# Negated maxima on semaphores of their own, later MLP pieces, and a last block whose first twelve heads GpSimd scales

## The edit

Four things change together.

- The transposes of the negated maxima get semaphores of their own, `neg_filled` and `neg_free`, and leave `ORDER`. A piece no longer waits until the parts of an earlier transpose have been read, and a transpose no longer waits for earlier pieces.
- The pieces of the first three blocks begin at tile 9 instead of 7, those that run in the last block at tile 8 instead of 7. The tables' later entries move by one entry, and the last pieces stand one or two tiles later.
- In the last step SP runs `spread_inverses` for twelve heads in place of `move_inverses`, and GpSimd multiplies. The tables, the matrix `spread`, `rden` and both `last_broadcast` functions go.
- The first-half products of the last block's MLP are put in another order: three of the four stand ahead of the last `times_v`.

```diff
-SLOTS = [(0, 7), (0, 9), (0, 11), *((g, kt) for g in (1, 2) for kt in range(1, KT - 1, 2)), (3, 1)]
-LAST_SLOTS = [*((0, kt) for kt in (7, 8, 9, 11, 12)), *((1, kt) for kt in (1, 2, 3, 4, 5, 6, 7, 8, 9, 11, 12))]
-SPREAD_UNITS = list(zip(SLOTS, PIECES)) + [((3, 7), "tr0"), ((3, 9), "tr1"), ((3, 11), "lg")]
-EARLY_UNITS = list(zip(LAST_SLOTS, PIECES)) + [((2, 4), "tr0"), ((2, 5), "tr1"), ((2, 6), "lg")]
-SPREAD_STATS, EARLY_STATS = [(2, 6), (3, 2)], [(1, 8), (2, 0)]
+SLOTS = [(0, 9), (0, 11), *((g, kt) for g in (1, 2) for kt in range(1, KT - 1, 2)), (3, 1), (3, 3)]
+LAST_SLOTS = [*((0, kt) for kt in (8, 9, 11, 12)), *((1, kt) for kt in (1, 2, 3, 4, 5, 6, 7, 8, 9, 11, 12)), (2, 0)]
+SPREAD_UNITS = list(zip(SLOTS, PIECES)) + [((3, 9), "tr0"), ((3, 11), "tr1"), ((3, 12), "lg")]
+EARLY_UNITS = list(zip(LAST_SLOTS, PIECES)) + [((2, 5), "tr0"), ((2, 6), "tr1"), ((2, 7), "lg")]
+SPREAD_STATS, EARLY_STATS = [(2, 8), (3, 4)], [(1, 9), (2, 1)]
...
-    order = [("neg", 0)]
+    order = []
     for n in range(STEPS):
-        order += [("neg", n + 1) if u == "neg" else (u, n // NG - 1) for _, u in plan(n)]
-    order += [(u, NB - 1) for u in BC_UNITS + MLP_UNITS + LN_UNITS]
+        order += [(u, n // NG - 1) for _, u in plan(n) if u != "neg"]
+    order += [(u, NB - 1) for u in MLP_UNITS + LN_UNITS]
...
             def spread_inverses(b):
+                heads = H if b.n0 < STEPS - 1 else H - HG
                 wait(sp, den_inverted, b.block(1))
                 wait(sp, att_scaled, b.block(scale=2))
-                sp.dma_start(inv_scr.rearrange("h (c n) -> (h c) n", n=64), den_inv[:, :]).then_inc(inv_stored, 16)
+                sp.dma_start(inv_scr.rearrange("h (c n) -> (h c) n", n=64)[0:heads * QB // 64, :],
+                             den_inv[0:heads * QB // 64, :]).then_inc(inv_stored, 16)
                 sp.wait_ge(inv_stored, b.block(1, 16))
...
                 if s.n0 == STEPS - 1:
-                    move_inverses(s)
+                    spread_inverses(s)
...
             for b in range(NB - 1):
                 scale_attention(b)
                 router_norm(b)
+            scale_attention(NB - 1)
...
                     wait(dve, neg_high, s.count(1, 1))
                     dve.tensor_tensor(out=neg_parts[:, 1, :], in0=neg_bank(s)[0:HG * QT, 0:128], in1=neg_parts[:, 0, :],
-                                      op=ALU.subtract).then_inc(spare_free, 1)
+                                      op=ALU.subtract).then_inc(neg_free, 1)
...
                     bank_turn(("neg", s.n0))
-                    wait(pe, spare_free, s.use("neg"))
...
-                    if s.n0 == STEPS - 1 and kt in LAST_BC_AT:
-                        last_broadcast(LAST_BC_AT[kt])
...
             last, past = Step(STEPS - 1), Step(STEPS)
-            times_v(last, KT - 1)
...
-            last_w1(0, 0)
+            for m in (0, 2, 3):
+                last_w1(m, 0)
+            times_v(last, KT - 1)
+            last_w1(1, 0)
             turn_heads()
-            last_w1(1, 0)
             turn_heads_back()
-            last_w1(2, 0)
-            last_w1(3, 0)
```

More of the change, by code:

```diff
@@ L59 @@
 ONES_ROWS = 36
-LATE_LOADS = 9
+LATE_LOADS = 8
 CH = C // 2
@@ L1343, in bank_turn @@
                     pe.wait_ge(a_free, before + 1)
+                elif before is not None and before[0] == "neg":
+                    pe.wait_ge(neg_free, before[1] + 1)
                 elif before is not None:
@@ L1385, in unit @@
                 wait(pe, spare_free, b.use(name if s.n0 < STEPS else first_of(name)))
-                if name.startswith("bc"):
-                    if name == "bc0":
-                        pe.wait_ge(rden_ready, 16)
-                    last = pe.matmul(ps_m[:, :], spread[:, int(name[2]), :], rden[:, :], start=True, stop=True)
-                elif name.startswith("w1_"):
+                if name.startswith("w1_"):
                     m, n = int(name[3]), int(name[4])
@@ L1419, in unit @@
                 last.then_inc(spare_filled, 1)
-            def last_broadcast(k):
-                b, rows = Step(STEPS - 1), 128 if k == 0 else HG * DH
-                wait(pe, spare_free, b.use(f"bc{k}"))
-                if k == 0:
-                    pe.wait_ge(rden_ready, 16)
-                pe.matmul(ps_m[0:rows, :], spread[:, k, 0:rows], rden[:, :],
-                          start=True, stop=True).then_inc(spare_filled, 1)
             def last_w1(m, k):
                 if (m, k) == (0, 0):
-                    wait(pe, spare_free, Step(STEPS - 1).use("w1_0"))
+                    pe.wait_ge(att_scaled, 2 * NB)
+                    pe.wait_ge(spare_free, Step(STEPS - 1).use("w1_0"))
+                if k == 0 and m >= 2:
+                    pe.wait_ge(exp_done, (STEPS - 1) * TILES + HG * (KT - 1))
                 product = pe.matmul(tail_banks[m], w1_sb[:, k, m * 128:(m + 1) * 128], att_t[:, k, :],
```

70 lines of the change are left out of this document (21 added, 49 removed).

## What the kernel has to compute

```python
q = (x @ Wq + bq).reshape(B, N, 16, 16); k = (y @ Wk + bk)...; v = (y @ Wv + bv)...
attn = softmax(einsum('bnhd,bmhd->bhnm', q, k) / sqrt(16))
out = einsum('bhnm,bmhd->bnhd', attn, v).reshape(B, N, 256)
h = relu(out @ W1 + b1)                 # 256 -> 512
x = x + tanh(g_xattn[0]) * (h @ W2 + b2)
# router on layernorm(x): logits (2048 x 16), softmax over the 2048 tokens,
# each of 16 experts takes its 64 best tokens, three 256x256 layers, weighted scatter-add
x = x + tanh(g_ffn[0]) * ffn(layernorm(x))
```

## Where the time went without the edit

| what | value |
|---|---|
| three runs | 834.42, 840.57, 838.55 us; median 838.55 |
| profiled execution | 835.39 us, span 833.6 us |
| busy: PE, DVE, ACT, POOL | 727.0, 606.8, 519.4, 105.2 us |
| mean granted TensorE clock | 0.928 of full speed |
| steps 1, 2, 3 (no MLP pieces) | 33.88, 33.87 and 33.90 us each |
| steps 4 to 7 (first block with pieces) | 42.17, 39.35, 38.29, 36.87 us |
| step 15 | 28.12 us |

### One profiled run, no edit

How to read it: one execution, slowest core, us unless ns; L and a number is a source line. 1 busy time by engine, 2 the same in 40 slices (tenths; PEclk the granted TensorE clock), 3 DMA queues, 4 the chain that set the end, 5 groups by cost and what they waited for, 6 DMA issues and landing times.

```text
span 833.6 us, 12245 instructions
## 1 busy us (share of the span) xinstructions
PE 727.0 (87%) x4486; PEld 320.9 (39%) x4486; DVE 606.8 (73%) x1174; ACT 519.4 (62%) x1033; POOL 105.2 (13%) x112
## 2 busy tenths in 40 slices
PE   7999859999998999999889999999799998955950
PEld 4734323333333343443333344333344432344530
DVE  3266849999998787989868889889578876456320
ACT  3434248878887686778767867788576789530210
POOL 0221240000001000002010000200100200162561
PEclk9977869999999899999989999999999999987995
DMA  6688720000101010100120010102010360592235
GB/s 159 208 132 262 179 86 2 26 7 21 28 2 53 2 27 2 27 7 22 30 77 27 1 28 1 27 2 83 24 27 1 100 205 13 170 287 80 44 31 107
DMA packets 42711, 54.58 MB, mean 65 GB/s; under 512 B 7066, under 2 KB 33835, under 8 KB 42268
## 3 DMA queue, kind: packets, MB, share of 16 engines
q1 hardware_dynamic: 38988, 47.71, 20.4%
q0 software_dynamic: 2576, 5.25, 3.4%
q10 hardware_dynamic: 1088, 0.85, 0.4%
HBM read 35.10 MB, written 18.21 MB: 64 GB/s over the span
## 4 chain that ended last, share of the span: by engine, by line
PE 75%; DMA 7%; DVE 6%; ACT 5%; issue 3%; SPq 1%; POOL 1%; ACTq 0%; POOLq 0%
PE ps_v L1462 23%; PE ps_a L1358 14%; PE ps_s L1477 14%; PE ps_s L1311 4%; PE ps_a L1395 3%; PE ps_a L1400 3%; PE ps_s L1619 3%; DVE cmax L1054 2%; PE ps_a L1363 2%; ACT region L956 2%; DMA split_own<-inv_scr 2%; PE ps_s L1334 1%; PE ps_s L1299 1%; DMA inv_scr<-den_inv 1%; ACT split_own L956 1%
## 5 line engine op out<-in xcount | busy, mean ns | idle before, releaser
L1054 DVE TENSOR_REDUCE cmax<-ps_a 128x1 f32<-128x512 f32 x768 | 483.7, 683 | 110.0 <-PE ps_a L1358 106.3
L956 ACT ACTIVATE region<-ps_s 128x512 f32<-128x512 f32 (+1 forms) x543 | 289.7, 601 | 98.5 <-PE ps_s L1477 80.0
L1477 PE MATMUL ps_s<-rows 50*128 50x512 f32 (+1 forms) x807 | 293.4, 452 | 20.3 <-ACT region L956 14.9
L1358 PE MATMUL ps_a<-rows 48*128 48x512 f32 x768 | 277.4, 459 | 4.0 <-DVE cmax L1054 3.2
L1477 PEld LDWEIGHTS ps_s<-rows 50*128 50x128 f32 (+1 forms) x807 | 130.8, 185 | 134.1 <-ACT region L956 86.3
L1358 PEld LDWEIGHTS ps_a<-rows 48*128 48x128 f32 x768 | 125.7, 193 | 137.1 <-DVE cmax L1054 108.6
L956 ACT ACTIVATE split_own<-ps_s 128x512 f32<-128x512 f32 (+1 forms) x264 | 142.5, 601 | 41.8 <-PE ps_s L1477 40.5
L1462 PE MATMUL ps_v<-region 128*17 128x512 f32 (+1 forms) x1112 | 150.7, 614 | 2.6 <-ACT region L956 1.8
L1462 PE MATMUL ps_v<-split_own,region 128*17 128x512 f32 (+1 forms) x552 | 74.4, 611 | 1.0 <-ACT split_own L956 1.0
L1395 PE MATMUL ps_a<-xn_t,w_sb 128*128 128x256 f32 x96 | 29.7, 436 | 12.8 <-POOL xn_t L761 8.6
L1299 PE MATMUL ps_s<-zeros 128*128 128x256 f32 x96 | 26.8, 444 | 16.0 <-DVE finalists L1213 14.1
(11 more groups left out here) (156 smaller groups left out, 514.0 us busy)
## 6 DMA issues: line engine op xcount, KB each, us to landing
region<-in_ew SPq DMA_DIRECT2D x10, 1024.0 KB, 11.0
rows<-q_scr SPq DMA_DIRECT2D x32, 128.0 KB, 2.8
rows<-k_scr SPq DMA_DIRECT2D x6, 400.5 KB, 10.3
rows<-q_scr SPq DMA_DIRECT2D x32, 64.0 KB, 2.8
odd_sum<-zeros SPq DMA_DIRECT2D x1, 2048.0 KB, 12.0
out<-x SPq DMA_DIRECT2D x4, 512.0 KB, 6.1
out<-odd_sum POOLq DMA_DIRECT2D x1, 2048.0 KB, 13.3
att_raw<-pv_raw SPq DMA_DIRECT2D x60, 32.0 KB, 2.0
```

Of the source, the lines that this page charges most:

```text
L956: act.activation(probs(s, kt)[0:keys, h, :], score_bank(s, j)[0:keys, :], ACT.Exp, scale=SCALE).then_inc(exp_done, 1)
L1054: dve.reduce_max(into[:, h % 2, h // 2, t, c:c + 1], bank, AX.X).then_inc(a_free, 1)
L1358: last = pe.matmul(bank, scores_of(q_rows[s.g][rows, h // 2, t * 128:(t + 1) * 128]), scores_of(k_rows[s.g][rows, h // 2, c * 512:(c + 1) ...
L1477: pe.matmul(score_bank(s, j)[0:keys, :], scores_of(k_rows[s.g][rows, h // 2, kt * 128:kt * 128 + keys]), scores_of(q_rows[s.g][rows, h // ...
```

## Forecast, written ahead of the run

TensorE was taken to bound the kernel, standing still for GpSimd's scaling and VectorE's maxima. From 835.4 us, -7.9 - 7.0 - 10.0 - 4.8 + 2.6 = -27.1 gave 808.3, stated as 809 us; range 800 to 821.

## Timing with the edit

Run time went down by 3.1%.

Four runs of the changed kernel gave 807.04 to 814.18 us, median 808.67, and four of the kernel before 829.13 to 840.57, median 836.48. The ratio is **0.9689, with a 95% interval of 0.9603 to 0.9774**. The forecast was 809. The profiled execution took 807.96 us (span 806.2, mean clock 0.942) against 835.39 (span 833.6, 0.928): 27.4 us in both readings. I account for the spans.

What follows compares the result with a forecast made beforehand.

Steps and rivals of the forecast that it cites:

- First pieces later, waits: Steps 4 to 14: TensorE's three waits for GpSimd's scaling, 8.6 us, shrink to 0.7 us by later pieces: -7.9 us.
- Maxima semaphores, waits: Tile 11, steps 4 to 14: ten 1.43 us waits for VectorE's negated-maxima parts shrink to 0.43 us: -10.0 us.
- Slow stretches: Stretches at 1.2 GHz disappear: -7.0 us behind first pieces in steps 4, 8, 12; -4.8 us behind maxima waits.
- the count by waits: Four of the ten maxima waits were each charged one slow stretch, 1.2 us apiece, 4.8 us together.
- Steps 4 to 7 at 36, 37 or 38, 37 and 36 us: Forecast step lengths in the middle blocks of the changed profile, at a clock of 1.00.
- The last step: Step 15 to second-half products: broadcasts save 1.5 us, late early ranking adds 1.4, a slow stretch 1.2: net +2.6 us.
- The DMA's order: SP's queue, step 15: candidates land behind the inverses' spreads; early ranking starts at 706.6, not 704.2, adding 2.4 us.
- starts 4 us later: Sign in step 15: an early ranking 4 us later, rather than 6, would mean the candidates overtook the spreads.
- (1): Steps 4 to 14: the remaining 0.43 us waits still lower TensorE's clock; 813 to 821 us, chance 0.12.
- (2): Tile 11's pieces: the bank's turn, not the semaphore, holds them; 10.0 + 4.8 us stay, 823 us, chance 0.07.
- (3): Blocks' first pieces still wait because GpSimd's scaling comes later; 7.9 + 7.0 us stay, 823 us, chance 0.04.
- (4): VectorE sets the pace of steps with pieces; nothing gained to step 14, slower at 838 to 841.5 us, chance 0.02.

## Review

### Why the prediction was right, and where it was not

The total came out within 0.4 us, with a sum of -27.1 against -27.4 in the profile. That closeness is in part luck. The two kinds of wait went as forecast, but the maxima's term was too large, the slow stretches were charged to single waits and priced too low, and the last step came out of other parts than forecast; the errors have opposite signs. The shares below are estimates worked out from the traces named with them.

- **First pieces later, waits: -7.9.** Right in mechanism and nearly in size. All three waits are gone; the 0.7 us that I left in the third block is gone too. Block 1 with semaphores alone takes 149.13 us in its four steps, with both edits 146.85, all at a clock of 1.00: 2.28 us for a wait that is 2.67 us there, or 0.85 us for 1 us of wait. For the 8.6 us of before that makes **-7.3**.
- **Maxima semaphores, waits: -10.0.** The price of a wait was mis-sized. What stays is 0.34 us instead of 0.43, but 1.09 us of wait are worth 0.7, so the term measures some **-6.8**. The mistake was to take a wait that vanishes for time that vanishes.
- **Slow stretches: -7.0 - 4.8 = -11.8.** What is left of 28.9 when 7.3 and 6.8 are taken off is **-14.8**; it is a remainder, not a measurement. The price of one was too low: step 4 before, 42.17 us, less the 38.67 of the semaphores alone is 3.5, of which 0.8 is the wait for the maxima; 2.7 us remain, and 0.2 more if the first wait, 0.28 us longer there, is allowed for. I had 2.4 to 3.4 for it, and took nearer the lower end. And the stretches do not belong to single waits: each edit alone takes most of the seven away (three are left with the semaphores, one with the later pieces, two of these at a new place), so the two gains, 13.7 and 20.5 us over steps 4 to 14, add up to more than the 28.9 of both. The step that failed here is the count by waits: with the later pieces alone, none of the four that I had charged to the maxima is left.
- **Steps 4 to 7 at 36, 37 or 38, 37 and 36 us.** Measured 35.39, 37.00, 37.16, 37.30. Step 7 has one piece more than before (262 records for 254), which step 4 gave up; the forecast missed the one and with it the other.
- **The last step: +2.6.** Measured +1.25, and out of other parts than the forecast's. Its 1.2 us for a slow stretch before the turn back: TensorE stood 0.81 us there and the clock stayed. A slow stretch came at the start of the step instead, and its 2.26 us of ScalarE's waits took the place of the broadcasts' 1.49. The early ranking came 4.4 us later against step 15's start, not 6.4: the store landed in 1.84 us instead of the 3.67 of step 4, and the load took 1.7 instead of 2.5. It decided nothing, because the three products, which I had put partly in time when TensorE waits, held the last `times_v` by 2.0 us and VectorE stood 2.03 us for the turned heads. Only the 2.6 us from there to the second half were right (693.21 to 695.75).
- **The DMA's order.** Right, but the test that I gave for it was not: "starts 4 us later" was to mean that the candidates overtook the spreads. It started 3.8 us later against its wait (9.01 for 5.18), and they did not overtake: 4.1 us for the store behind the spreads, 2.3 in front of them, and the store landed at 674.2, when GpSimd had begun on the spread inverses (674.07). The Trainium skill, "DMA: Bandwidth & Descriptors", section on queues, rings and completion order, says that each DMA engine takes a queue's descriptors in ring order; these two landings agree.
- **Rivals.** (1) No step from 4 to 14 reads below 1.00, so waits of 0.34 us do not lower the clock there. That their shortness is the reason is not shown, as ten waits of 1.4 us did not lower it with the later pieces alone. (2) The bank's turn is the remaining wait, as forecast, and not a longer one. (3) The first piece does not wait. (4) VectorE is busy 90% in step 4 (32.00 of 35.40) and 93% in step 6, where it was 76% and 90%: it had the room that step 1 showed. The Trainium skill, "TensorE: Matmul & The Clock Gate", section on a second failure mode by cycling of PSUM queues, tells of a clock that swings because TensorE pauses briefly between groups of matmuls. Steps 4 to 14 do not show that after, with their short waits; the start of step 15, where TensorE was busy 1.88 of the last 2 us before the clock fell, could be such a case, and no run here settles it.

What stays open is why each edit alone takes most of the slow stretches away, and why the clock falls at the start of a step: of step 8 in both kernels with one edit, of step 15 in all eight with both and without products in step 14, of none from 4 to 15 in the kernel before. TensorE's last standstill ahead of the one at the copy, 0.56 us that end some 2.4 us before it, is the same in the kernels whose clock stays. Shown is that the stretch in step 15 does not come from the last block's code, did not go with a shift by 5.9 or 10.4 us, and does not need the standstill that it seems to follow; and that the two profiles with a small product per tile from the end of step 14 on do not have it. Whether the moment decides, or the dense steps before it, these runs do not settle.

### What to carry to other kernels

Price a removed wait by a kernel that has it removed at the same clock, not by its length: here two thirds of one kind and 0.85 of the other showed as time saved. Work moved into a wait costs only what exceeds that wait, so spread it over several waits, and ask first which of two late things is waited for: the early ranking came 4.4 us later here, and the second half no later for it (34.74 us without that delay, 34.75 with it). Do not charge slow stretches to single waits, and where two edits both take some away, do not add their gains.

### What the runs showed of the hardware

- The granted clock fell to 1.2 GHz after 2 us in which TensorE had been busy for 2.00 us (products only in the standstill, 660.54), 1.88 us (the change, 661.07) or 1.55 us (semaphores alone, 401.08), and stayed at 2.4 GHz behind waits of 1.4 us: behind six of ten in the kernel before, behind all ten with the later pieces alone.
- A 24 KB store from SBUF landed after 1.4 to 4.1 us. The candidates' store took 4.1 us behind the spreads, 2.3 in front of them and 1.6 in the kernel before; the inverses' store took 1.8, and 1.4 behind the candidates' trip. Of these only 4.1 against 2.3 is tied to the order in the queue by a run.
- A product of 128 x 128 zeros by itself between other work costs 0.42 us at the high clock; in a row of 25 or 45 it costs 0.24 or 0.23 (5.9 and 10.4 us for step 2). With one per tile the clock stayed at 1.00 through step 15, at a price as high as that of the slow stretch.
